# A 3x3 convolution on TensorE: six half-width products replaced by three full ones on a shifted copy

**Trace summary.** The page is one execution under the profiler, slowest core; times in us unless marked ns, Lnnn a source line. Parts: engine busy times, 40 slices in busy tenths (PEclk is TensorE's granted clock), DMA queues, the critical chain, the costliest instruction groups (busy, mean ns, idle before and its releaser), DMA issues.

```text
span 1359.1 us, 25002 instructions
## 1 busy us (share of the span) xinstructions
PE 1218.3 (90%) x8358; PEld 724.3 (53%) x8358; DVE 921.0 (68%) x1940; ACT 582.9 (43%) x1111; POOL 131.8 (10%) x134
## 2 busy tenths in 40 slices
PE   5665999999999888989988599999999997999896
PEld 5663544544444466666665444454444455565554
DVE  4888666666666478788777666666666645767765
ACT  2332233233233566666555123323323346766762
POOL 4000000000000023333333300000000000000000
PEclk9886999999999899999999699999999998999998
DMA  9755444444444314355544374444444400233212
GB/s 162 157 115 206 136 129 122 135 132 123 131 134 112 48 28 138 121 143 143 143 96 96 107 263 129 126 132 131 125 130 134 127 23 1 96 143 142 98 48 96
DMA packets 141542, 163.07 MB, mean 120 GB/s; under 512 B 67536, under 2 KB 133328, under 8 KB 137504
## 3 DMA queue, kind: packets, MB, share of 16 engines
q1 hardware_dynamic: 140400, 161.80, 43.0%
q10 hardware_dynamic: 1072, 0.35, 0.2%
HBM read 135.94 MB, written 26.18 MB: 119 GB/s over the span
## 4 chain that ended last, share of the span: by engine, by line
issue 43%; PE 33%; DVE 19%; ACT 2%; POOL 2%; DMA 1%; DVEq 0%; POOLq 0%; ACTq 0%; SPq 0%
PE ps L638 18%; PE ps L623 3%; PE ps L616 3%; DVE zs L1100 2%; DVE xball L1298 2%; PE ps L693 2%; DVE zs L1204 2%; DVE xball L1352 2%; PE ps L784 2%; PE ps L719 2%; DVE sg L1070 2%; POOL rstd L550 2%; DVE var L1192 2%; DVE xball L1218 1%; DMA xs<-x 1%
## 5 line engine op out<-in xcount | busy, mean ns | idle before, releaser
L909 ACT ACTIVATE zs<-ps 127x448 f32 (+1 forms) x128 | 120.7, 943 | 431.1 <-PE ps L638 431.1
L638 PE MATMUL ps<-xs,tabs 128*128 128x432 f16 (+3 forms) x1344 | 251.5, 343 | 4.1 <-DVE xs L1151 3.2
L638 PE MATMUL ps<-xs,mb 128*128 128x432 f16 (+3 forms) x1344 | 249.7, 342 | 0.0
L1147 DVE CAST xs<-xs 128x448 f16<-128x448 f32 x128 | 50.4, 394 | 213.0 <-ACT xs L903 213.0
L638 PEld LDWEIGHTS ps<-xs,tabs 128*128 128x128 f16 x1344 | 126.7, 98 | 125.7 <-issue 18.5
L638 PEld LDWEIGHTS ps<-xs,mb 128*128 128x128 f16 x1344 | 126.4, 98 | 120.0 <-issue 21.4
L1131 DVE TENSOR_TENSOR xs<-zs,xs 128x448 f16<-128x448 f16 (+1 forms) x128 | 118.7, 927 | 19.4 <-DVE xs L1128 12.0
L784 PE MATMUL ps<-xball,ftb 128*128 128x448 f32 x224 | 109.6, 613 | 15.8 <-DVE ftb L1289 9.4
L1148 DVE TENSOR_REDUCE xsum<-xs 128x448 f32 (+1 forms) x128 | 115.3, 901 | 0.0
L719 PE MATMUL ps<-sg,mixT 128*128 128x448 f32 x224 | 109.6, 571 | 5.0 <-ACT sg L957 4.9
L550 POOL TENSOR_TENSOR rstd<-var,k 128x8 f32<-128x8 f32 x56 | 94.3, 1683 | 167.9 <-DVE var L1195 167.9
(11 more groups left out here) (151 smaller groups left out, 1519.8 us busy)
## 6 DMA issues: line engine op xcount, KB each, us to landing
xball<-x SPq DMA_DIRECT2D x20, 1568.0 KB, 9.3
tabs<-tabm_dram SPq DMA_DIRECT2D x64, 448.0 KB, 3.5
mb<-tabm_dram SPq DMA_DIRECT2D x64, 448.0 KB, 3.8
y<-xball SPq DMA_DIRECT2D x15, 1568.0 KB, 5.8
tabs<-tab_dram SPq DMA_DIRECT2D x64, 168.0 KB
mb<-tab_dram SPq DMA_DIRECT2D x64, 168.0 KB
xs<-x SPq DMA_DIRECT2D x8, 896.0 KB, 6.4
xs<-x SPq DMA_DIRECT2D x8, 672.0 KB, 5.4
```

The source lines that it names most:

```text
L638: mm = nc.tensor.matmul(bank[:, cols(lo, hi)], tm[j][:, a, o:o + P], x2h[:, j % 2, b, cols(lo + d, hi + d)], start=(n_ == 0), stop=(n_ == ...
L909: nc.scalar.activation(channel(c)[0:VALID, :], ps[0:VALID, 2 + j % 2, 0:COLS], ACT.Copy).then_inc(conv_kept, 1)
```

**Timings so far.**

- time, median of 3 runs: 1361.08 us (1360.42 to 1362.41)
- profiled execution, its own time: 1360.93 us
- its span: 1359.1 us
- TensorE matmul busy: 1218.3 us (90%), 8358 instructions
- VectorE busy: 921.0 us (68%)
- ScalarE busy: 582.9 us (43%)
- GpSimd busy: 131.8 us (10%)

**Task.**

```python
mu = x.mean(axis=1, keepdims=True)
var = x.var(axis=1, keepdims=True)
x1 = (x - mu) * jax.lax.rsqrt(var + EPS)
x1 = x1 * ln_g[None, :, None, None] + ln_b[None, :, None, None]
x2 = jax.nn.silu(dw_conv(x1, w_dw3, [(1, 1), (1, 1)]))
x_sym = dw_conv(x2, w_dw5, [(2, 2), (2, 2)]) + dw_conv(x2, w_dw7, [(3 * d, 3 * d), (3 * d, 3 * d)], dilation=(d, d))
x_t = dw_conv(x2, w_1x9, [(0, 0), (4, 4)])
x_f = dw_conv(x2, w_7x1, [(3, 3), (0, 0)])
s = x_sym + x_t + x_f
...
```

**Patch.**

`zshift` is a second buffer of z: partitions 0 to 63 hold the first row of the next row pair, partitions 64 to 127 the second row of the pair before, so that a single product of full width takes both neighbour rows. ScalarE makes it with two copies per channel (`shift`); GpSimd fills it once per half with zeros, and with ones in two partition rows that mark where a neighbour row exists. The table of a channel has two blocks of 128 in place of three, and comes by four transfers in place of three; the bias table has two rows. In VectorE's `split` the sum over pixels goes behind the low part.

```diff
-L3 = len(D3) * P
+L3 = 2 * P
+LB = 4 * P
...
+        zshift = xs[:, 6 * COLS:8 * COLS].bitcast(F16).rearrange("p (k t n) -> p k t n", k=ZPAR, t=2)
...
             def load_taps3(j, c):
-                sp.dma_start(t3[j][0:EVEN, :, :], taps_3(c, 0, EVEN)).then_inc(taps3_in[j], 16)
-                sp.dma_start(t3[j][EVEN:VALID, :, :], taps_3(c, EVEN, VALID)).then_inc(taps3_in[j], 16)
-                sp.dma_start(t3[j][VALID:P, :, :], taps_b(c)).then_inc(taps3_in[j], 16)
+                up = slice(PITCH, PITCH + PAD_ROW)
+                sp.dma_start(t3[j][0:PAD_ROW, :, :], taps_3(c, 0, 1, L3)).then_inc(taps3_in[j], 16)
+                sp.dma_start(t3[j][up, :, 0:P], taps_3(c, PITCH, 1, P)).then_inc(taps3_in[j], 16)
+                sp.dma_start(t3[j][up, :, P:L3], taps_3(c, PITCH, 0, P)).then_inc(taps3_in[j], 16)
+                sp.dma_start(t3[j][PAD_ROW:P:PITCH, :, :], taps_b(c)).then_inc(taps3_in[j], 16)
...
+                if h == 0:
+                    pool.wait_ge(tabs_ready, 6)
+                    pool.wait_ge(cent_ready, PAIRS * GROUPS)
+                else:
+                    pool.wait_ge(rstd1_ready, PAIRS * GROUPS)
+                    pool.wait_ge(root2_ready, h * PAIRS)
+                    pool.wait_ge(z_ready, (h + 1) * PAIRS * GROUPS)
+                edges = ((slice(0, PITCH), slice(0, 2), slice(0, COLS), 0.0), (slice(PITCH, P), slice(0, 2), slice(0, COLS), 0.0),
+                         (slice(32, PITCH), slice(0, 1), slice(0, COLS - HB), 1.0),
+                         (slice(PITCH + 32, P), slice(0, 1), slice(HB, COLS), 1.0))
+                for e, (rows, parts, span, value) in enumerate(edges):
+                    nc.gpsimd.memset(zshift[rows, :, parts, span], value).then_inc(edges_set, 1)
+                    pool.wait_ge(edges_set, h * 4 + e + 1)
...
                 def dw3(c, j, blk):
                     n = h * C + c
                     pe.wait_ge(taps3_in[j], taps3_uses(h, blk))
-                    pe.wait_ge(z_copied, n + 1)
+                    pe.wait_ge(z_shifted, n + 1)
                     if h or not (isinstance(c, int) and c < 2):
                         pe.wait_ge(silu_ready, n - 1)
                     bank = ps[:, j % 2, 0:COLS]
-                    zc = zbuf_parts[:, j % 2]
-                    parts = ((0, 0), (0, 1), (1, 0))
-                    for a, b in parts:
-                        o = D3.index(0) * P
-                        nc.tensor.matmul(bank, t3[j][:, a, o:o + P], zc[:, b], start=(a == 0 and b == 0), stop=False)
-
-
-                    for a, b in parts:
-                        for d, half_m in ((-1, slice(C, 2 * C)), (1, slice(0, C))):
-                            lo, hi = max(0, -d), CHUNKS - max(0, d)
-                            taps_d = t3[j][:, a, D3.index(d) * P:(D3.index(d) + 1) * P]
-                            mm = nc.tensor.matmul(bank[half_m, cols(lo, hi)], taps_d[:, half_m], zc[:, b, cols(lo + d, hi + d)],
-                                                  start=False, stop=(a == 1))
+                    for a, b in ((0, 0), (0, 1), (1, 0)):
+                        nc.tensor.matmul(bank, t3[j][:, a, 0:P], zbuf_parts[:, j % 2, b], start=(a == 0 and b == 0), stop=False)
+
+                    for a, b in ((0, 0), (0, 1), (1, 0)):
+                        mm = nc.tensor.matmul(bank, t3[j][:, a, P:L3], zshift[:, j % 2, b], start=False, stop=(a == 1))
                     mm.then_inc(dw3_ready, 1)
...
+                def shift(c, j):
+
+                    act.wait_ge(z_copied, h * C + c + 1)
+                    if h or not (isinstance(c, int) and c < ZPAR):
+                        act.wait_ge(dw3_ready, h * C + c - 1)
+                    else:
+                        act.wait_ge(edges_set, (h + 1) * 4)
+                    q = j % ZPAR
+                    settle(act)
+                    up = slice(PITCH, PITCH + PAD_ROW)
+                    nc.scalar.activation(zshift[0:PAD_ROW, q, :, 0:COLS - HB], zbuf_parts[0:PAD_ROW, q, :, HB:COLS], ACT.Copy)
+                    nc.scalar.activation(zshift[up, q, :, HB:COLS], zbuf_parts[up, q, :, 0:COLS - HB],
+                                         ACT.Copy).then_inc(z_shifted, 1)
...
+                act.wait_ge(edges_set, (h + 1) * 4)
+                for c in range(ZPAR):
+                    shift(c, c)
                 silu(0, 0)
                 for c in range(TBUF):
                     silu(c + 1, (c + 1) % TBUF)
+                    shift(c + ZPAR, c)
                     keep(c, c)
                 with act.Fori(1, C // TBUF - 1) as it:
                     for j in range(TBUF):
                         silu(it * TBUF + j + 1, (j + 1) % TBUF)
+                        shift(it * TBUF + j + ZPAR, j)
                         keep(it * TBUF + j, j)
...
                     hi, lo = x2h[:, buf, 0], x2h[:, buf, 1]
                     v.tensor_copy(hi, x2f[:, buf, :]).then_inc(x2hi_ready, 1)
+                    dve.wait_ge(x2hi_ready, n + 1)
+                    v.tensor_tensor(lo, x2f[:, buf, :], hi, ALU.subtract).then_inc(x2_ready, 1)
                     v.tensor_reduce(xsum[:, :, bass.ds(c, 1)].rearrange("p b o -> p (b o)"),
                                     x2f[:, buf, :].rearrange("p (r b) -> p b r", b=HB), AX_X, ALU.add).then_inc(xsum_done, 1)
-                    dve.wait_ge(x2hi_ready, n + 1)
-                    v.tensor_tensor(lo, x2f[:, buf, :], hi, ALU.subtract).then_inc(x2_ready, 1)
```

More of the change, by code:

```diff
@@ L21 @@
 VALID = P - 1
-EVEN = P - 16
+PAD_ROW = PITCH - 1
 HALVES = 2
@@ L34 @@
 SPLIT = GRP * GRP * RPC
-D3 = (-1, 0, 1)
 DM = (3, 2, 1, 0, -1, -2, -3)
-L3 = len(D3) * P
+L3 = 2 * P
+LB = 4 * P
 LM = len(DM) * P
@@ L109, in conv_attention_kernel @@
         tab3_dram = scratch("tab3_dram", (C, 2, TAB3), F16)
-        bias_dram = scratch("bias_dram", (C, 2, L3), F16)
+        bias_dram = scratch("bias_dram", (C, 2, LB), F16)
         zs = sb("zs", [P, CHUNKS, HB, C], F32)
@@ L198, in conv_attention_kernel @@
         fm = wsc[0:C, 768:768 + TABM]
-        fb = wsc[0:C, 1792:1792 + L3]
-        tabs16 = mb[0:C, 0:TABM + TAB3 + L3].bitcast(F16).rearrange("p (t n) -> p t n", t=2)
+        fb = wsc[0:C, 1792:1792 + LB]
+        tabs16 = mb[0:C, 0:TABM + TAB3 + LB].bitcast(F16).rearrange("p (t n) -> p t n", t=2)
         ps = ctx.enter_context(nc.psum_tensor("ps", [P, 8, 512], F32))
@@ L245, in conv_attention_kernel @@
         z_copied = sem("z_copied")
+        edges_set = sem("edges_set")
+        z_shifted = sem("z_shifted")
         dw3_ready = sem("dw3_ready")
@@ L314, in taps_m, with taps_3 @@
             return bass.AP(tabm_dram, c * 2 * TABM, [[1, P], [TABM, 2], [1, LM]])
-        def taps_3(c, lo, hi):
-            return bass.AP(tab3_dram, c * 2 * TAB3 + lo, [[1, hi - lo], [TAB3, 2], [1, L3]])
+        def taps_3(c, first, shift, width):
+            return bass.AP(tab3_dram, c * 2 * TAB3 + first + shift * P, [[1, PAD_ROW], [TAB3, 2], [1, width]])
         def taps_b(c):
-            return bass.AP(bias_dram, c * 2 * L3, [[2 * L3, 1], [L3, 2], [1, L3]])
+            return bass.AP(bias_dram, c * 2 * LB, [[L3, 2], [LB, 2], [1, L3]])
         def spaced(kk):
@@ L336, in taps3_uses @@
         def taps3_uses(h, blk):
-            return (h * (C // TBUF) + blk + 1) * 48
+            return (h * (C // TBUF) + blk + 1) * 64
         def tapsm_uses(h, blk):
@@ L438, in _ @@
                     sp.wait_ge(conv_ready, (h + 1) * C)
+                    sp.wait_ge(xsum_done, (h + 1) * C)
                     sp.wait_ge(pads_ready, 1)
@@ L509, in _ @@
             tables_step(nc.gpsimd.memset(fb, 0.0))
-            for d, upper, which in ((-1, 1, 0), (0, 1, 3), (0, 0, 4), (1, 0, 2)):
-                o = D3.index(d) * P + upper * PITCH
+            for blk, upper, which in ((0, 1, 3), (0, 0, 4), (1, 0, 2), (2, 1, 3), (2, 0, 4), (3, 1, 0)):
+                o = blk * P + upper * PITCH
                 tables_step(nc.gpsimd.tensor_scalar(fb[:, o:o + PITCH], fb[:, o:o + PITCH], rv[:, 0, which:which + 1], None, ALU.add))
@@ L518, in _ @@
             at = 0
-            for t, n in ((fm, TABM), (f3, TAB3), (fb, L3)):
+            for t, n in ((fm, TABM), (f3, TAB3), (fb, LB)):
                 hi, lo = tabs16[:, 0, at:at + n], tabs16[:, 1, at:at + n]
@@ L555, in _ @@
                     pool.wait_ge(conv_ready, (h + 1) * C)
+                    pool.wait_ge(xsum_done, (h + 1) * C)
                     nc.gpsimd.memset(xw[0].rearrange("p (y w) -> p y w", w=PITCH)[:, :, W:], 0.0).then_inc(pads_ready, 1)
@@ L921, in _ @@
                         silu(c + 1, (c + 1) % TBUF)
+                    if c + ZPAR < C:
+                        shift(c + ZPAR, c % TBUF)
                     keep(c, c % TBUF)
```

**Effect.** Faster: a run takes 1.5% less time than it did.

The changed kernel takes 1341.05 us (median of 4 runs, 1339.85 to 1341.89) against 1360.75 us of the kernel before (4 runs in the same comparison). The ratio is 0.9848, 95% interval 0.9826 to 0.987: 1.5% faster, 19.7 us. Its profiled execution took 1341.44 us with a span of 1339.6 us.

What follows compares the result with a forecast made beforehand. The prediction took TensorE to bound the convolution stage: 25.6 us saved over 128 channels, less 4 to 5 us at the starts of the halves, about 21 us. It forecast 1340 us, range 1331 to 1354.

Steps and rivals of the forecast that it cites:

- TensorE sets the pace of the channel stage, so its saving comes off the time: Convolution stage: TensorE goes from block to block, 5.08 us a channel; saving 0.20 us a channel, 25.6 us in all.
- Six full products take 1.14 us where nine took 1.34: 3x3 convolution of each channel on TensorE: six products of 448 columns take 1.14 us, against 1.34 us for nine.
- A copy on ScalarE takes 0.9 to 1.0 us, and both stay behind the merged block: ScalarE, each channel: 0.9 to 1.0 us a copy, at worst 1.45; chain of 2.8 us under the 3.74 us merged product.
- the strongest way to the other side: Copies of 1.7 us or more: chain 4.3 us and over, channel loses 0.4 us, about 1410 us; chance of slower 0.11.
- The fourth table load is hidden: Table transfers of each channel: the fourth load and its smaller pieces, four channels ahead, add no time.
- The start of the second half costs some 3 us: Second half's start: GpSimd memsets and a shift come before TensorE, the first silu waits for two shifts; some 3 us.
- The start of the first half costs 1 us: First half's start: VectorE's other work hides most of the added memsets and shifts, leaving say 1 us.

**Why the prediction was right in its size and wrong at the starts of the halves.**

The kernel is 1.5% faster, 1341.05 us for 1360.75, because the 3x3 convolution no longer changes TensorE's tile shape twice in every channel: the channel went from 5.07 to 4.87 us, 128 times, some 26 us, of which some 6 us were given back at the start of the second half. The first half gained 1.3 us beside that, and 1.8 us were lost outside the channel stages.

- *TensorE sets the pace of the channel stage, so its saving comes off the time.* Right. With full-width products and nothing else of the change (the taps of the neighbour rows left out), a kernel took 1335.79 us with a channel of 4.87 us; with the half-width products put back into the changed kernel it took 1371.11 us with a channel of 5.10 us.
- *Six full products take 1.14 us where nine took 1.34.* Right, 1.13 measured. The saving isn't in the columns: with all twelve products in half width the channel took the same 5.09 us as with six, and six half-width products behind half-width ones took 0.59 us against 0.57 for three full ones. It is the two changes of shape, about 0.1 us each. The page "TensorEngine Tiling (Array Packing)" of the Trainium skill, under "Key Properties", says that changing the tiling mode, not just the tile, drains the engine; by that rule two blocks of another shape cost as much as one with the same two changes, and the trace agrees, with 5.09 us a channel for two such blocks and 5.10 for one.
- *A copy on ScalarE takes 0.9 to 1.0 us, and both stay behind the merged block.* Right: 0.91 and 0.92 us, done 1.16 us before TensorE needs them. The page "ScalarE: Activation LUTs" of the Trainium skill, under "What ACT_TABLE_LOAD costs", has 186 ns and 0.833 ns an element for immediate operands, which makes an estimate of 906 ns for 864 elements; the trace agrees, with 911 and 920. With every copy done twice TensorE waited 0.71 us at each channel and the time was 1461.89 us. That was the strongest way to the other side; it exists, and lay 1.16 us off.
- *The fourth table load is hidden.* Right: with the three loads of the kernel before, the channel of the full-width products alone is the same 4.87 us. The sum over pixels moved behind the low part, which the prediction left out, is no part of the gain per channel either: alone it left the channel at 5.07 and gave a ratio of 0.9985 (0.9969 to 1.0002).
- *The start of the second half costs some 3 us.* Mis-sized, and this is the step that failed: its first product came 6.0 us later behind the last operation that writes z, its first merged block 5.2 us, the 3x3 behind that another 0.7 us, and the whole stage kept 6.9 of its 13.1 us. The prediction's two copies make 1.9 of its 3 us, which leaves about 1 us for the memsets, with no row for them. They took 5.66 us, from 766.62 to 772.28 us, and the first copy started at 772.42 us. Of the 6.0 us the copies make 2.0, as much as in the first half where the memsets are hidden, and the memsets the other 4. With 1,856 elements instead of 5,312 they took 2.79 us, the first product came 2.86 us earlier, and the time was 1337.08 us.
- *The start of the first half costs 1 us.* Wrong in sign: its channels gained 14.4 us where 13.1 follow from the channel time. The memsets are hidden there: GpSimd has done them by 113.82 us, and the last z operation starts at 118.06. The copies do delay the first product, from 3.96 to 5.92 us behind that start. But the first merged block came 0.7 us sooner (11.10 us behind it in place of 11.79), as it did with the moved sum alone (11.11), and the next 3x3 followed it after 4.42 us in place of 5.26, because before the change that block ran mostly at half clock, as the last section shows. The prediction had put both at nothing. The two misses, some 3 us too little and 2 us too much, nearly cancelled: that 1340 came so close is partly luck.

**What to carry to other kernels.**

On an engine without gaps, compare the starts of blocks, not the durations: here the half-width products looked no dearer than the full ones, and the loss was in the steps into and out of their shape. Work moved to another engine is free as long as its chain, and not only its sum, fits under the block that the pacing engine has meanwhile; measure that slack, because work beyond it goes into the time: with 1.8 us more of copies on a slack of 1.16, each channel took 0.88 us longer. Price what happens once per stage by a row, too: four memsets that no row had priced took as much as 28 channels saved.

**What the runs showed of the hardware.**

TensorE got through its first merged block of the first half faster after the change: from its start to the next 3x3 it took 4.42 us, against 5.26 before. TensorE's timeline there, first before, then after:

```profile
129.46 5.42 PE L638 MATMUL ps<-xs,tabs 128*128 128x448 f16 x21 [3.21 <-DVE xs L1151]
134.72 0.73 PE L616 MATMUL ps<-xs,mb 128*128 128x448 f16 x3
```

```profile
129.16 4.26 PE L653 MATMUL ps<-xs,tabs 128*128 128x448 f16 x21 [0.54 <-DVE xs L1185]
133.58 0.73 PE L636 MATMUL ps<-xs,mb 128*128 128x448 f16 x3 [0.15 <-issue]
```

The stretches of both traces around it show the clock (us, then the busy time and instructions of each engine, TensorE's granted clock, DMA share and GB/s); first before, then after:

```profile
121.60:126.20 4.60, 4.57 (x18) 1.28 (x18) 4.10 (x18) 0.64 (x1) 1.63 (x3) 0.55 1.00 420
126.20:129.40 3.20, 0.04 (x2) 0.00 (x0) 2.99 (x11) 0.63 (x1) 0.00 (x0) 0.97 1.01 426
129.40:132.60 3.20, 3.14 (x9) 1.31 (x10) 3.05 (x6) 0.00 (x0) 0.00 (x0) 0.50 0.96 394
```

```profile
123.90:128.40 4.50, 4.42 (x12) 1.63 (x12) 3.98 (x22) 3.72 (x4) 1.62 (x3) 0.50 0.99 415
128.40:129.10 0.70, 0.22 (x1) 0.00 (x0) 0.70 (x2) 0.44 (x1) 0.00 (x0) 0.50 1.18 502
129.10:129.80 0.70, 0.64 (x2) 0.28 (x3) 0.70 (x2) 0.19 (x1) 0.00 (x0) 0.50 0.84 358
129.80:133.50 3.70, 3.62 (x20) 1.80 (x18) 3.51 (x7) 1.84 (x2) 0.00 (x0) 0.98 0.96 393
```

Before, the full clock of 2.4 GHz was granted while TensorE stood idle for 3.2 us between its first 3x3 products and the merged block, and was back at half, 1.2 GHz, when that block began. After, the shift delays the same 3x3 products by 2.4 us, the idle time shrinks to 0.5 us, and the clock rises 0.7 us into the block. In these two traces the later start left TensorE better off.

No experiment moves the start alone, but the other traces go the same way. With full products alone, so without the shift and its delay, TensorE stood idle for 4.1 us (a granted clock of 0.80 from 126.8 to 130.9 us) and then ran most of the block at half clock (0.50 from 130.9 to 136.0); it took 6.26 us. With the sum moved alone it took 5.41 us. In the changed kernel and its variants with a single shift it took 4.42 us each time. The clock no longer sets that time: with fewer elements in the memsets the full clock was granted through the whole block (1.00 from 128.6 to 133.0), and it took 4.42 us all the same. There, as in the changed kernel, the next 3x3 starts 0.1 us behind the copies of the third channel, which by the times are what it waits for.

The other 1.8 us, of which 1.1 lie between the channels of the first half and the last z of the second, have no cause that the runs isolate. In the traces of the eight kernels that stretch takes from 325.0 to 327.2 us.
